# A decoder layer on one core: the second half of a slot's scores is issued ahead of the second chunk of maxima

## The diff under test

TensorE issues the second half of a slot's scores (`scores(m)`) right behind the first group of side jobs, and the second chunk of maxima (`unit(c)`) behind it. The lists of VectorE and ScalarE stay as they were.

```diff
                 scores(n)
                 for each in one:
                     job(*each)
+                scores(m)
                 unit(c)
-                scores(m)
                 for each in two:
                     job(*each)
                 unit(d)
```

## The program it belongs to

```python
q = _split(Q @ Wq.T)
k = _split(K @ Wk.T)
v = _split(V @ Wv.T)
scores = jnp.einsum('bhsd,bhtd->bhst', q, k) / jnp.sqrt(jnp.float32(DIM_K))
attn = jax.nn.softmax(scores, axis=-1)
out = jnp.einsum('bhst,bhtd->bhsd', attn, v)
```

## The kernel as it stood

| | before |
|---|---|
| time, median of 3 runs | 1034.1 us (1033.58 to 1034.86) |
| profiled execution | 1035.64 us, span 1033.9 us |
| mean granted TensorE clock | 0.961 |
| TensorE busy | 917.0 us (89%) |
| VectorE busy | 754.0 us (73%) |
| ScalarE busy | 672.9 us (65%) |
| GpSimd busy | 378.1 us (37%) |

### Its profile

One profiled execution on the slowest core, in us unless ns is written; L12 is line 12 of the kernel. 1 busy time (PEld: TensorE's weight loads), 2 busy tenths in 40 slices (PEclk: granted clock), 3 DMA queues, 4 the chain that ended last, 5 costly groups with the idle time before them and its releaser, 6 DMA issues. The chain is left out here.

```text
span 1033.9 us, 23786 instructions
## 1 busy us (share of the span) xinstructions
PE 917.0 (89%) x8538; PEld 545.9 (53%) x8674; DVE 754.0 (73%) x1949; ACT 672.9 (65%) x1372; POOL 378.1 (37%) x542
## 2 busy tenths in 40 slices
PE   5564689999999999999999999999999999997593
PEld 4442355556555655566556655565556444443373
DVE  7443877777878787878787878787878888872263
ACT  3452347877787777777778787777877676676120
POOL 5444423442444254424542354225332200210165
PEclk9696989999999999999999999999999999999697
DMA  5878651764176507650675157614751112021230
GB/s 177 280 234 251 219 171 62 239 211 141 49 239 198 170 20 233 218 166 26 194 222 193 50 174 233 197 55 140 221 166 44 56 47 80 7 83 36 63 102 18
DMA packets 125232, 146.98 MB, mean 142 GB/s; under 512 B 10970, under 2 KB 110915, under 8 KB 122811
## 3 DMA queue, kind: packets, MB, share of 16 engines
q1 hardware_dynamic: 121803, 140.46, 43.2%
q0 software_dynamic: 1920, 4.39, 1.2%
q10 hardware_dynamic: 1392, 0.60, 0.2%
HBM read 91.28 MB, written 53.95 MB: 140 GB/s over the span
## 5 line engine op out<-in xcount | busy, mean ns | idle before, releaser
L1069 DVE TENSOR_REDUCE mx<-bank 128x1 f32<-128x512 f32 x768 | 505.2, 687 | 140.9 <-PE bank L1279 103.4
L914 ACT ACTIVATE pr<-bank 128x512 f32<-128x512 f32 x832 | 466.0, 601 | 175.7 <-PE bank L1279 167.2
L1279 PE MATMUL bank<-qs,ks_raw 128*128 128x256 bf16 x1664 | 309.8, 274 | 19.8 <-issue 9.7
L1279 PE MATMUL bank<-ks_raw,qs 128*128 128x512 bf16 (+1 forms) x888 | 260.6, 331 | 12.7 <-DVE mx L1069 10.6
L1279 PE MATMUL bank<-pr,vb 128*9 128x256 f32 x3328 | 221.6, 380 | 3.2 <-ACT pr L914 0.7
L574 POOL TENSOR_TENSOR zp<-zp,smx 128x512 f32<-128x512 f32 x116 | 120.4, 1038 | 280.6 <-DVE smx L1118 280.6
L1279 PEld LDWEIGHTS bank<-qs,ks_raw 128*128 128x128 bf16 x1664 | 156.5, 98 | 102.6 <-ACT pr L914 18.6
L1279 PEld LDWEIGHTS bank<-ks_raw,qs 128*128 128x128 bf16 x1024 | 89.6, 98 | 148.8 <-DVE mx L1069 90.8
L1279 PEld LDWEIGHTS bank<-pr,vb 128*9 128x9 f32 x3328 | 69.1, 90 | 95.2 <-issue 37.8
L1118 DVE CUSTOM_DVE_ANT_0 zp<-bank,bias_raw 128x256 f32<-128x256 f32 x240 | 91.2, 419 | 23.0 <-DMA bias_raw<-d_rel 15.7
L976 ACT ACTIVATE pT<-bank 128x512 f32<-128x512 f32 x128 | 76.8, 600 | 29.6 <-PE bank L1339 29.3
(11 more groups left out here) (189 smaller groups left out, 918.3 us busy)
## 6 DMA issues: line engine op xcount, KB each, us to landing
bias_raw<-d_rel SPq DMA_DIRECT2D x64, 512.0 KB, 4.6
d_rel<-qe SPq DMA_DIRECT2D x120, 256.0 KB, 3.4
ks_raw<-d_k SPq DMA_DIRECT2D x96, 300.8 KB
d_k<-kp SPq DMA_DIRECT2D x24, 401.0 KB, 5.2
ctxs<-in_ctx_dram SPq DMA_DIRECT2D x8, 768.0 KB, 5.2
qs<-d_q SPq DMA_DIRECT2D x32, 144.0 KB
sq<-d_sq SPq DMA_DIRECT2D x29, 144.0 KB
sk<-d_sk SPq DMA_DIRECT2D x87, 48.0 KB
```

The source lines that it names most:

```text
L914: nc.scalar.activation(pr[:, n % NPR, :], b_sc[n % 3][:, :], ACT.Exp, scale=SCALE).then_inc(s_ex, 1)
L1069: nc.vector.tensor_reduce(mx4[:, h, st, c % NFC:c % NFC + 1], bank[:, 0:CH], AX, ALU.max).then_inc(s_mr, 1)
L1279: return nc.tensor.matmul(dst, lhsT, rhs, start=start, stop=stop, skip_group_check=shared)
```

## Expected

TensorE was taken as the bound (244 of 250 us busy in both middle stretches). Filling second-chunk waits would win 5 us, half returning as other waits: 1034.1 - 2.5 = about 1031.5 us, range 1023 to 1041.

## Measured

The kernel needs nearly the same time, 0.36% more.

The kernel after takes 1036.6 us (median of 20 runs, 1032.3 to 1039.8); in the same comparison the kernel before takes 1032.2 us (median of 20, 1030.1 to 1035.2). The ratio is 1.0036 with a 95% interval of 1.0024 to 1.0048: slower by 2.5 to 5.0 us. The profiled execution after took 1037.2 us with a span of 1035.5 us and a mean granted clock of 0.961, as before.

A forecast was written before the change was run, and what follows sets the result against it.

The forecast's parts named there:

- the sum: Whole kernel: 26 second-chunk waits times 0.2 us give 5 us, half returns as later waits; 1034.1 - 2.5 = about 1031.5 us.
- about 27 us of real waits at chunks, a third of them at the second chunk: TensorE's chunk loads: of 68.2 us waiting for VectorE, 41 us taken as fixed drain behind products, leaving about 27 us real.
- 174: Product loads: 2784 in sixteens, each group taken to be followed by a load showing a fixed 0.43 us drain.
- The 26 waits: Second chunk: some 26 waits for VectorE, each filled by 0.2 us of scores, giving 5 us.
- the way to the other side: VectorE gets second chunks 0.21 us later, halves wait for ScalarE's bank; 30 to 40 more waits, 1039 us; slower 0.34.
- The wait that the prediction pointed at: Second chunk at 508.79: 0.25 us waiting for VectorE's maximum, scores queued behind; the new order fills up to 0.21 us.

## Afterwards

### Why the prediction was wrong

The forecast was a gain of 2.5 us, likeliest 1031.5 us in a range of 1023 to 1041, with 44% on faster. Measured were 1036.6 us and a ratio to the kernel before of 1.0036 (1.0024 to 1.0048): inside the range, on the wrong side.

**The main cause.** The second chunk (a matmul whose scores VectorE reduces to a maximum; a half is two matmuls whose scores ScalarE takes the exponential of) now reaches VectorE about 0.22 us later, in each slot that has one, and where VectorE's chain of maxima sets the pace, that delay runs through to the products. In the traces the loss is 2.6 us, and 2.2 us of it remain when ScalarE's exponentials are cut to 0.38 us, for the most part in the same places. This is the trace of slots 335 and 336 of the 416 before, TensorE's loads and then VectorE (x4 at the start is the short chunk of 65 columns a head):

```profile
825.74 0.17 PEld L1279 LDWEIGHTS bank<-ks_raw,qs 128*128 128x128 bf16 x4 [0.43 <-DVE mx L1069]
825.99 0.10 PEld L1279 LDWEIGHTS bank<-ks_raw,qs 128*128 128x128 bf16 x1
827.25 0.10 PEld L1279 LDWEIGHTS bank<-ks_raw,qs 128*128 128x128 bf16 x1 [0.36 <-DVE mx L1069]
828.17 0.55 PEld L1279 LDWEIGHTS bank<-pr,vb 128*9 128x9 f32 x16 [0.23 <-issue]
```

```profile
826.08 0.43 DVE L1072 TENSOR_REDUCE mx<-bank 128x4 f32<-128x260 f32 x1 [0.72 <-PE bank L1279]
826.51 2.48 DVE L1069 TENSOR_REDUCE mx<-bank 128x1 f32<-128x512 f32 x4
```

and after:

```profile
826.51 0.18 PEld L1279 LDWEIGHTS bank<-ks_raw,qs 128*128 128x128 bf16 x4 [0.43 <-DVE mx L1069]
826.62 0.34 PEld L1279 LDWEIGHTS bank<-qs,ks_raw 128*128 128x128 bf16 x4
826.98 0.10 PEld L1279 LDWEIGHTS bank<-ks_raw,qs 128*128 128x128 bf16 x1
828.24 0.10 PEld L1279 LDWEIGHTS bank<-ks_raw,qs 128*128 128x128 bf16 x1 [0.36 <-DVE mx L1069]
829.16 0.55 PEld L1279 LDWEIGHTS bank<-pr,vb 128*9 128x9 f32 x16 [0.23 <-ACT pr L914]
```

```profile
826.85 0.43 DVE L1072 TENSOR_REDUCE mx<-bank 128x4 f32<-128x260 f32 x1 [0.52 <-PE bank L1279]
827.50 2.48 DVE L1069 TENSOR_REDUCE mx<-bank 128x1 f32<-128x512 f32 x4 [0.22 <-PE bank L1279]
```

Before, the second chunk starts 0.25 us behind the first and VectorE goes on without a gap; after, 0.47 us behind, because four loads of the halves lie between in place of two. VectorE stands idle 0.22 us, then works 2.48 us through four maxima in both traces, and the products come 2.43 us behind the first chunk before (828.17 - 825.74) and 2.65 us after (829.16 - 826.51).

**How firmly that is shown.** Two sizes were changed, each in both orders. "Middle" is slots 13 to 311, "last" slots 312 to 415, where the side jobs run out; the figures are what the new order costs in the traces.

| | middle | last sequence | both |
|---|---|---|---|
| kernel as it is | +0.9 us | +1.7 us | +2.6 us |
| exponential over half of its columns | +0.9 us | +1.4 us | +2.2 us |
| maximum over half of its columns | +0.1 us | +3.3 us | +3.4 us |

By these sums the cost in the middle goes when VectorE's maxima are short and stays when ScalarE's exponentials are. In the last sequence either engine suffices for a loss, so the sums don't say which of them acts in the kernel as it is. The single pairs of slots do, from one pair's products to the next:

| slots | as it is | short exponentials | short maxima |
|---|---|---|---|
| 312, 322, 325, 331, 335, 361, each with the slot behind it | +1.20 us | +1.20 us | +0.46 us |
| 329 and 330 | +0.50 us | +0.22 us | 0.00 us |
| 340 and 341 | +0.12 us | -0.09 us | +0.12 us |
| twelve pairs from 344 to 393 | -0.02 us | +0.01 us | +2.06 us |

The first row is VectorE's: it doesn't change when ScalarE is unloaded. It is worth 1.2 of the 1.7 us. ScalarE's part is the third row, and the second row is taken up below. (What is missing to the sums are small pairs, the largest of them slots 333 and 334 with -0.11 us as it is.) What ScalarE could cost stands in the fourth: with VectorE unloaded, the second half of the scores, which waits for ScalarE to free one of three banks, holds the chunk behind it, 0.17 us in each of twelve pairs, and in the kernel as it is these twelve lose nothing. With the new order in the last sequence alone the figures of the second and third row come again within 0.01 us, and so do those of five of the six pairs of the first.

**A third part: GpSimd.** In slots 329 and 330 the layer norm's two VectorE instructions take longer in the new order, with no change to them or to GpSimd's work. First before:

```profile
815.63 0.65 DVE L1057 TENSOR_SCALAR x<-y,mv,rs 128x128 f32<-128x128 f32 x2
816.27 0.42 POOL L545 TENSOR_TENSOR mt<-m,mp 8x128 f32<-8x128 f32 x1
```

then after:

```profile
815.99 0.96 DVE L1057 TENSOR_SCALAR x<-y,mv,rs 128x128 f32<-128x128 f32 x2
816.45 0.42 POOL L545 TENSOR_TENSOR mt<-m,mp 8x128 f32<-8x128 f32 x1
```

Before, the pair ends as GpSimd's L545 starts; after, the second of them lies over L545 and takes 0.58 us in place of 0.39. The traces of all eight kernels agree: of the 128 instructions of this kind, the 18 that L545 ran through took 0.52 to 0.58 us, and no other took more than 0.46. In the kernel as it is the new order brings this about in two places, here and in slots 17 and 18 (0.92 us for 0.60), where TensorE's wait for the normalized rows grows from 0.29 to 0.70 us. The two pairs of slots cost +0.50 and +0.41 us, of which the longer norms are some 0.3 each. So up to 0.6 of the 2.6 us passes through GpSimd, and half of the middle's +0.9 is one place. With short exponentials both orders meet L545 seven times, which is why these two pairs cost only +0.22 and +0.13 there; other pairs make up for most of it (five, from slots 69 and 70 on, cost 0.10 us each in place of 0.06), so the equal +0.9 of the middle is in part chance.

**Where TensorE stands still.** TensorE's real stalls can be estimated from the starts of neighbouring matmuls less the smallest regular spacing of the same pair; the choice of that spacing moves the figures by up to half a us, and 136 of the 768 long chunks have no matmul record in the traces of the two kernels, so the load's start stands for theirs. In the last sequence the second halves wait 4.5 us before and 7.3 after, the chunks 11.8 and 10.3. With short exponentials it is 2.2 and 2.0, and 11.7 and 13.0; with short maxima 4.5 and 7.3, and 2.4 and 2.9. In the kernel as it is, 2.8 us of new waiting for ScalarE passes partly while TensorE would have waited for VectorE anyway; take ScalarE's waits away and the chunks wait longer. In the middle neither moves (chunks 2.9 and 2.8 us, second halves 1.0 and 0.8): there the cost stands in front of side jobs, 20.7 and 21.6 us, such as the transposes of the maxima and of the normalized rows, which need VectorE's results.

**What failed in the sum.** The step was "about 27 us of real waits at chunks, a third of them at the second chunk", of which the half in front would win 5 us and keep 2.5. It took idle time of the weight-load side for idle time of TensorE. (The 27 us itself is near the trace by luck: there are 187 groups of product loads and not 174, but 171 of them have a chunk behind them. The 26 waits in the sum come from no row.) By matmul starts, stalls at chunks between 250 and 930 us of the kernel before are 14.6 us: 8.2 at the third chunk, 3.5 at the second, 2.9 at the first. In the new order the stalls at the second chunk do fall, from 3.5 to 1.3 us, but those at the first rise by 0.9. And the two things that cost time, VectorE's later feed and the second half's wait for ScalarE's bank (+2.8 us in the last sequence), had no term in the sum; they stood only in the way to the other side. Most of the stalls lie in the last sequence; from 250 to 750 us the chunks stall 2 to 3 us in all, since the matmuls go on streaming while a load waits. In the Trainium skill, the page "TensorE: Matmul & The Clock Gate", section "Step-by-step: what each phase is for", gives 216 ns from one 512-column matmul to the next; the trace agrees: after a 512-column chunk the next matmul that needn't wait starts 0.216 us later (median), although its load shows idle time.

**What was right.** The wait that the prediction pointed at, 0.25 us before a second chunk at 508.79 us, did shrink. The products around it, first before:

```profile
505.09 0.55 PEld L1279 LDWEIGHTS bank<-pr,vb 128*9 128x9 f32 x16 [0.32 <-issue]
...
509.33 0.55 PEld L1279 LDWEIGHTS bank<-pr,vb 128*9 128x9 f32 x16 [0.21 <-ACT pr L914]
```

then after:

```profile
504.62 0.55 PEld L1279 LDWEIGHTS bank<-pr,vb 128*9 128x9 f32 x16 [0.23 <-issue]
...
508.74 0.55 PEld L1279 LDWEIGHTS bank<-pr,vb 128*9 128x9 f32 x16 [0.32 <-ACT pr L914]
```

4.24 us have become 4.12. But only six pairs of slots in the middle gain so, the same place in six sequences: together -0.8 us, where the sum had -5 for the whole kernel. All other pairs of slots together cost +1.7 us there. The prediction's strongest way to the other side named both mechanisms that the runs found, VectorE fed 0.21 us late and the half's wait for ScalarE's bank. Its size for them, +5 us on 1034, is above the +2.6 us of the traces and at the upper end of the 2.5 to 5.0 us of the times. The weight given to it, 0.34 against 0.44 for faster, was too small, and it didn't have GpSimd.

**What stays open.** The times put the loss at 2.5 to 5.0 us, the traces at 2.6 us for slots 13 to 415. No cost shows outside these slots: up to slot 12 the trace after is 1.2 us shorter, behind slot 415 it is 0.2 us longer, and the two spans differ by 1.6 us in all. But the time up to slot 12 scatters by more than the loss, so one trace of each can't exclude a cost there. For the five pairs of the first row other than slots 335 and 336, VectorE's part is told by what changes it and not followed instruction by instruction.

### What to carry to other kernels

When two pieces of work on a full engine change places, ask of each whether it can start at once and what its consumer does meanwhile. Here the chunk in front was better even with VectorE's maxima cut to 0.42 us against ScalarE's 0.60: a piece that must wait for its bank holds back the one behind it, so which engine has the longer chain doesn't decide by itself. Count waits by the starts of the matmuls and not by the idle time of the weight loads, and count them by stage, since here two thirds of the loss arose in the sixth of the time where TensorE wasn't full. When unloading one suspect leaves the loss in place, unload the other too: both may be sufficient, and each can hide the other. Then compare place by place: equal sums can be made of different places, and a third engine can be behind some of them.

### What the runs showed of the hardware

The whole times scatter by 5 us and more (1030.1 to 1035.2 us in 20 runs), yet the steady part repeats to 0.05 us between programs that share it: slots 13 to 311 took 605.70 and 605.66 us in the two kernels that have the old order there, 606.59 and 606.60 us in the two with the new. A difference of 0.1% can be read from one trace each if it is taken from such a stretch.

Part of the scatter sits in the start. The kernel before and the one with the new order from slot 312 on have the same instructions up to there, yet reached slot 12's last products at 170.8 and 164.9 us. From 130 to 150 us the mean granted clock of TensorE was 0.83 in the first (first line), a mixture of its two levels of 2.4 and 1.2 GHz, and 1.00 in the second (second line), all at the upper one; TensorE was busy 15.9 and 17.6 of these 20 us. From the first load of slot -1 to that of slot 2 they took 11.1 and 7.0 us. Whether the clock is the cause of that difference or goes with it isn't shown.

```profile
130.00:150.00 20.00, 15.89 (x115) 10.53 (x110) 14.02 (x36) 8.57 (x16) 4.16 (x4) 0.83 0.63 200
```

```profile
130.00:150.00 20.00, 17.59 (x168) 11.48 (x170) 16.32 (x43) 11.73 (x24) 5.63 (x9) 1.00 0.56 182
```

Weight loads of the full 128 rows ran under matmuls of the full 128 rows: the two matmuls of a half followed each other every 0.109 us (median, 250 to 930 us), each with a new load of 0.098 us. The Trainium skill's page "TensorE: Matmul & The Clock Gate", section "The mechanism", says that a load overlaps running matmuls only where the row groups differ, and in the same section that a load into the background weight buffer is pulled ahead. The measured spacing agrees with the second sentence and not with the first.
